# Where the turned keys of a local attention lie: a ring of two tiles instead of tiles with a border

**Profile.** The page is one execution under the profiler, slowest core; times in us unless marked ns, Lnnn a source line. Parts: engine busy times, 40 slices in busy tenths (PEclk is TensorE's granted clock), DMA queues, the critical chain, the costliest instruction groups (busy, mean ns, idle before and its releaser), DMA issues. The chain is left out here.

```text
span 4282.1 us, 95167 instructions
## 1 busy us (share of the span) xinstructions
PE 3694.1 (86%) x32450; PEld 2870.0 (67%) x32642; DVE 3425.7 (80%) x6539; ACT 3002.0 (70%) x5852; POOL 2355.9 (55%) x2780
## 2 busy tenths in 40 slices
PE   5776798988889988889998889898899898898996
PEld 3444576766767766767776767677677677677774
DVE  7997787878787878778878778788778788788785
ACT  4654577777777777777777777777677777777774
POOL 2332665655555655556656556555556565566562
PEclk8998899999999999999999999999999999999997
DMA  1000200000000000100000000000100000000000
GB/s 49 0 0 10 48 1 0 0 0 5 24 0 0 0 0 5 25 0 0 0 0 5 25 0 0 0 0 5 24 0 0 0 1 5 3 0 0 0 1 20
DMA packets 29089, 27.30 MB, mean 6 GB/s; under 512 B 8597, under 2 KB 26307, under 8 KB 27619
## 3 DMA queue, kind: packets, MB, share of 16 engines
q1 hardware_dynamic: 28898, 24.85, 2.3%
HBM read 22.75 MB, written 2.10 MB: 6 GB/s over the span
## 5 line engine op out<-in xcount | busy, mean ns | idle before, releaser
L1142 POOL TENSOR_TENSOR b_qk<-b_qk,b_other 128x512 f32<-128x512 f32 x768 | 968.7, 1282 | 781.2 <-DVE b_other L889 781.2
L1149 POOL TENSOR_TENSOR b_qk<-b_qk,b_inv 128x512 f32<-128x512 f32 x768 | 847.8, 1136 | 684.2 <-DVE b_inv L928 684.2
L1249 PE MATMUL b_mix<-b_y,b_wvo 128*128 128x128 f32 x6144 | 750.8, 275 | 0.7 <-ACT b_y L1027 0.7
L1249 PEld LDWEIGHTS b_mix<-b_y,b_wvo 128*128 128x128 f32 x6144 | 717.1, 192 | 1.7 <-ACT b_y L1027 1.5
L1027 ACT ACTIVATE b_y<-b_mix 128x512 f32<-128x512 f32 x768 | 421.6, 610 | 243.1 <-PE b_mix L1219 243.1
L887 DVE TENSOR_TENSOR b_qk<-b_proj,b_table 128x512 f32<-128x512 f32 x768 | 522.2, 680 | 38.4 <-ACT b_sq L1007 22.9
L889 DVE TENSOR_TENSOR b_other<-b_proj,b_table 128x512 f32<-128x512 f32 x768 | 520.5, 678 | 0.0
L1018 ACT ACTIVATE b_kT<-b_turned 64x512 f32<-64x512 f32 x768 | 455.7, 593 | 83.8 <-PE b_turned L1208 74.5
L1007 ACT ACTIVATE b_sq<-b_proj 128x512 f32<-128x512 f32 x768 | 430.5, 599 | 92.9 <-PE b_proj L1190 84.9
L1208 PE MATMUL b_turned<-ident,b_qk 128*128 128x128 f32 x3072 | 412.4, 277 | 85.8 <-ACT b_keys L1088 76.4
L892 DVE TENSOR_REDUCE b_ss<-b_sq 128x8 f32<-128x512 f32 x768 | 486.2, 673 | 0.0
(11 more groups left out here) (218 smaller groups left out, 6602.7 us busy)
## 6 DMA issues: line engine op xcount, KB each, us to landing
b_wqk<-in_Wqkv_dram SPq DMA_DIRECT2D x6, 1024.0 KB, 5.5
b_wvT<-in_WvT_dram SPq DMA_DIRECT2D x6, 512.0 KB, 7.7
b_wo<-in_Wo_dram SPq DMA_DIRECT2D x6, 512.0 KB, 9.5
a_xin<-in_xT_dram SPq DMA_DIRECT2D x1, 2048.0 KB, 7.9
a_xtok<-in_x_dram SPq DMA_DIRECT2D x8, 256.0 KB, 6.5
out_dram<-c_tok SPq DMA_DIRECT2D x8, 256.0 KB, 2.3
b_wqk<-in_W_dram SPq DMA_DIRECT2D x6, 341.0 KB, 3.2
b_qk_scale<-in_qk_scale_dram SPq DMA_DIRECT2D x6, 128.0 KB, 5.6
```

What stands on the lines that cost most here:

```text
L1142: pool.tensor_tensor(qk[:, i, j, :], qk[:, i, j, :], other[:, j, :], ALU.add).then_inc(rope_summed.sem, 1)
L1149: pool.tensor_tensor(x, x, inv[:, i, 8 * j:8 * j + 8].unsqueeze(2).to_broadcast([P, 8, DH]), ALU.mult).then_inc(normed.sem, 1)
L1249: mm = pe.matmul(mix[:, 0, 0:P], wvo[:, 2 * c + h, :], y[:, c, h, :], start=(h == 0 and c == 0), stop=(h == 1 and c == PAIRS - 1))
```

**Starting point.**

| what | value |
|---|---|
| time, median of 3 runs | 4285.21 us (4283.87 to 4291.77) |
| time of the profiled execution | 4283.92 us |
| span of the profiled execution | 4282.1 us |
| PE busy (TensorE matmuls) | 3694.1 us, 86% |
| PEld busy (TensorE weight loads) | 2870.0 us, 67% |
| DVE busy (VectorE) | 3425.7 us, 80% |
| ACT busy (ScalarE) | 3002.0 us, 70% |
| POOL busy (GpSimd) | 2355.9 us, 55% |
| mean granted TensorE clock, share of full speed | 0.942 |

**Computes.**

```python
WINDOW = 32
bq = q.reshape(b, h, nw, w, d)
def look(t):
    p = jnp.pad(t, ((0, 0), (0, 0), (1, 0), (0, 0), (0, 0)))
    return jnp.concatenate([p[:, :, :nw], p[:, :, 1:]], axis=3)
bk2, bv2 = (look(bk), look(bv))
...
mask = (it < jb) | (it > jb + w) | (jb == -1)
sim = jnp.einsum('bhwie,bhwje->bhwij', bq, bk2) * QK_SCALE
sim = jnp.where(mask, -jnp.finfo(sim.dtype).max, sim)
attn = jax.nn.softmax(sim, -1)
out = jnp.einsum('bhwij,bhwje->bhwie', attn, bv2)
```

**Patch.**

`kT` becomes a ring of eight blocks of 32 keys (two tiles of four blocks) for each pair of heads, without border columns. A window reads its block and the one before. For seven of the eight blocks these lie side by side; block 0 follows block 7, and the first 32 queries of every second tile read blocks 7 and 0 with a step of -7 blocks. The border copy and its semaphore go. Placing a half of k now waits until the same half of the scores of the tile before is done, since those scores read a block of the slot that is overwritten. One memset of 4,096 columns replaces two of 2,560.

```diff
-        qT, kT = sb("qT", [P, PAIRS, P]), sb("kT", [P, 2, PAIRS, 2, WIN + P])
+        qT, kT = sb("qT", [P, PAIRS, P]), sb("kT", [P, PAIRS, 2, 2 * TILES, WIN])
...
-        carried = event("carried")
...
-            dve.memset(kT[:, 0, :, :, :].rearrange("p c n t -> p (c n t)"), 0.0)
-            dve.memset(kT[:, 1, :, :, :].rearrange("p c n t -> p (c n t)"), 0.0).then_inc(fixed_made.sem, 1)
+            dve.memset(kT[:, :, :, :, :].rearrange("p c n b k -> p (c n b k)"), 0.0).then_inc(fixed_made.sem, 1)
...
                         wait(act, qk_turned, n - 1, p)
+                        if j >= 2:
+                            wait(act, scored, n - 2, j - 2)
                         pairs = slice(4 * (j % 2), 4 * (j % 2) + 4)
...
-                                cp = act.activation(kT[ch, o, pairs, h, WIN:], turned[j % 2][ch, :, :], ACT.Identity)
+                                cp = act.activation(kT[ch, pairs, h, TILES * o:TILES * o + TILES, :].rearrange("p c b k -> p c (b k)"),
+                                                    turned[j % 2][ch, :, :], ACT.Identity)
...
-                    if l1:
-                        o = (t - 1) % 2
-                        wait(act, qk_placed, n - 1)
-                        act.activation(kT[:, 1 - o, :, :, 0:WIN].rearrange("p c n t -> p (c n) t"),
-                                       kT[:, o, :, :, P:].rearrange("p c n t -> p (c n) t"), ACT.Identity).then_inc(carried.sem, 1)
...
-                        if j == 0:
-                            wait(pe, carried, n - 2)
...
                         for c in range(4):
+                            k = kT[:, 4 * j + c, :, :, :]
                             for w in range(TILES):
                                 q = slice(WIN * w, WIN * w + WIN)
-                                mm = pe.matmul(scores[q, j, P * c:P * c + P].rearrange("p (n k) -> p n k", n=2), qT[:, 4 * j + c, q],
-                                               kT[:, (t - 1) % 2, 4 * j + c, :, WIN * w:WIN * w + 2 * WIN],
-                                               start=False, stop=True, skip_group_check=True)
+                                b = TILES * ((t - 1) % 2) + w
+                                both = k[:, :, b - 1:b + 1, :] if b else k[:, :, ::1 - 2 * TILES, :]
+                                mm = pe.matmul(scores[q, j, P * c:P * c + P].rearrange("p (n b k) -> p n b k", n=2, b=2),
+                                               qT[:, 4 * j + c, q], both, start=False, stop=True, skip_group_check=True)
```

More of the change, by code:

```diff
@@ L976, in _ @@
         def _(act):
-            for ev in (staged, logged, rooted, squared, qk_placed, carried, exped, p_placed, keys_placed, placed, wvo_placed, f_staged, f_copied, f_normed, f_scaled, gated):
+            for ev in (staged, logged, rooted, squared, qk_placed, exped, p_placed, keys_placed, placed, wvo_placed, f_staged, f_copied, f_normed, f_scaled, gated):
                 act.sem_inc(ev.sem, 2 * ev.per)
```

**Forecast.** The prediction took TensorE and VectorE in turn to hold the tile loop, not ScalarE. Removed copy, added wait, ring and memset summed to about -1 us, giving a likeliest time of 4284 us, range 4270 to 4298 us.

**Effect.** Change in run time: +0.28%.

The kernel became slightly slower: 4296.24 us (median of 10 runs, 4293.53 to 4303.75) against 4284.43 us (10 runs, 4280.75 to 4291.77). The ratio is 1.0028, with a 95% interval of 1.0018 to 1.0037, so about 12 us were lost.

A forecast was written before the change was run, and what follows sets the result against it.

The forecast's parts named there:

- the ring: Key buffer: copies into it keep their shape, and seven of eight score matmuls read 64 adjacent keys as before.
- the sum: Whole kernel: all terms together about -1 us, likeliest time 4284 us; chance of within 0.2% 0.67.
- The copy: ScalarE: 192 border copies, 117.7 us, removed; little on the path, idle before emptying the mixing bank grows to 2.7 and 1.1 us.
- The added wait: Placing k: waits for the scores of the tile before, issued ahead by TensorE; should be met on arrival.
- The rival: Score matmuls reading blocks 7 and 0 backwards stream slower: 52 us before row maxima, 4337 us; slower by over 0.2%: 0.15.
- the term for the memset: Kernel start: the shorter memset runs once, ahead of a load that VectorE awaits anyway; put at nothing.

**Why the prediction was right on the ring and wrong on the sum.**

**Main cause.** The change merged two memsets of the keys at the start into one, which took one instruction out of VectorE's program ahead of all its loops. With the memset split in two again, and all else of the change in place, the kernel took 4285.17 us; with the two merged and nothing else changed, the old kernel took 4303.18 us, against 4286.24 us as it was, measured beside it on the same chip. The ring, the missing copy and the added wait together moved the time by less than the measurement can tell (ratio 0.9998, 0.9988 to 1.0008).

**The copy.** It was forecast that removing ScalarE's border copy would bring nothing, because ScalarE waits for TensorE's mixing right behind it. That held: ScalarE's busy time fell by 97 us, and its idle time ahead of that step rose from 243.1 to 339.0 us. The new idle times in two tiles, 2.59 and 0.99 us, are near the forecast 2.7 and 1.1.

**The added wait.** It was forecast to be met on arrival. With this wait alone added, the old kernel took 4287.15 us against 4284.36 us, which is within the measurement (ratio 1.0003, 0.9994 to 1.0013).

**The rival.** The strongest way to end slower was said to be a slower backward read of two key blocks, worth 52 us. The score matmuls took 276 ns each in both kernels, so it did not happen; the kernel ended slower in a way that was not named.

**The step that failed** is the term for the memset in the sum of about -1 us. It was put at nothing, because "the shorter memset at the start runs once and ahead of a load that VectorE awaits anyway"; with the two memsets put back the changed kernel was 11 us faster (4285.17 against 4296.24 us), and with them merged the old one was 17 us slower (4303.18 against 4286.24 us). Its run time indeed does not matter: the first rotation on VectorE starts at 441.6 us before and 441.2 us after. What mattered was what it did to the loops: with one instruction less ahead of them, the first subtraction of the maxima in the third tile, in the loop over sequences of layers 1 to 5, begins 196 ns instead of 110 ns behind the instruction ahead of it (medians), in every pass. Of ScalarE's two exponentials there the first starts no later and the second 47 ns later, and ScalarE's work behind it some 60 ns later, on into the next tile, which has the feed-forward part (medians over 25 passes, the changed kernel against the changed kernel with its memset split in two).

**From 86 ns to 12 us.** With TensorE kept at full clock in the feed-forward tile, by 20 unread transposes in the idle time that it has there, the kernels with and without the change took 4189.00 and 4185.36 us. So by the medians of four runs each, whose ranges overlap, some 4 us are the delay itself. An estimate from the tiles agrees: 25 feed-forward tiles longer by 0.09 us, and 0.11 us more in the third tile of the second sequence in five layers (16.09 against 15.98 us), make 2.8 us. The other 8 us or so go away when TensorE's clock does not fall. Without the transposes the granted clock of the whole kernel, averaged over the runs of each kernel, was 0.939 to 0.941 in the kernels with two memsets and 0.936 to 0.938 in those with one. Within the runs of one kernel 0.001 of it went with 1.0 to 2.5 us, so by this estimate the difference of 0.003 makes 3 to 7 us. The traces show how such time is lost: behind the same idle time of 3.31 us, the same feed took 5.60 us in one tile and 7.05 us in another, by how much of it fell into the half clock. The Trainium skill, in "TensorE: Matmul & The Clock Gate", Part 1, says that the throttled state is the default and that activity releases it; the trace agrees, since with work put into the idle time the granted clock over the tile was 1.00 in most feed-forward tiles instead of 0.83 to 0.94. Why the later start leaves more of the work at the half clock on the whole, over 48 feed-forward tiles, stays open. Single traces do not show it: in the loops of layers 1 to 5 the feed-forward tiles of over 30.2 us were 0, 7 and 6 of 30 in the traces of kernels with two memsets, and 6, 8 and 7 in those with one.

**What to carry to other kernels.**

A difference of a few tenths of a per cent after an edit need not come from what the edit is about: before explaining it, put back the number of instructions of each engine's program ahead of its loops, and see whether it stays. Where TensorE's clock falls in every round of a loop, small shifts are made larger by where the half-clock stretch lands; work put into the idle time ahead of it both settles the comparison and, here, brought 2.3% (4284.36 to 4185.36 us), eight times what the change cost. An engine's copy that ends in its own idle time is not worth removing for speed.

**What the runs showed of the hardware that was not expected.**

The place of an instruction in VectorE's program can cost time in each pass of a loop: 86 ns at one instruction, in all four traces of kernels with the shorter program and in none of the four with the longer one. In the first pass of a loop, the second sequence of a layer, the instruction began 443 to 460 ns behind its predecessor, not 110; instruction packets did move in that sequence. In the later passes it is not a transfer of program code in the pass itself: the instruction queues moved no packet in sequences 3 to 7 of any layer, yet the 86 ns (72 to 96 in single passes) were there in layers 1 to 5. The Trainium skill, in "Runtime: NRT & Kernel Launch", section "Instruction fetch mechanics", says that an engine's instructions come in blocks of 256, and that crossing from one block to the next is mostly hidden. That the 86 ns are such a crossing would fit, but where the blocks begin is not in the traces, so this is argued and not shown.

Reading keys with a negative step cost TensorE nothing that the traces show: one score matmul in eight reads so, and over all of them the mean stayed at 276 ns and the longest at 297 ns; half a tile's 32 took 1.08 us in both kernels.
